# A graph-attention kernel: prologue and last super-tile reordered, one normalised tile in four moved to ScalarE

## What was changed

- x is loaded in 7 pieces (2, 2, 4, 4, 4, 8, 8 tiles) where it was 5 (4, 4, 8, 8, 8); the statistics are aggregated in 5 units, the last two groups together.
- The fourth tile of groups 0 to 3 is normalised by ScalarE, of groups 4 and 5 by GpSimd; VectorE keeps one tile of group 6 and three of group 7.
- ScalarE sums `ysum` and writes `square`, as VectorE did between two `g_low`.
- On TensorE the transposes `c_wide` stand behind the turn of group 4 and the transpose of `low` behind that of group 5; ScalarE's order in the prologue changes with them.
- The last super-tile does its last 6 blocks by quarters, where it was 4. Its fourth quarter is read by one reduction on VectorE (it was a copy on ScalarE and an addition). The sum with x moves from GpSimd to VectorE, which computes max(acc * rt + xm, xm). The last store is in three parts, the last of two tiles.

```diff
     G = T // GT
-    CHUNK = (1, 1, 2, 2, 2)
+    CHUNK = (2, 2, 4, 4, 4, 8, 8)
     C = len(CHUNK)
-    UNITS = ((0, 1), (1, 2), (2, 4), (4, 6), (6, 7), (7, 8))
+    UNITS = ((0, 1), (1, 2), (2, 4), (4, 6), (6, 8))
     ST = 8
...
     GB0 = 4
-    LOW_AT = 3
+    LOW_AT = 4
     LAST = 4
     LAST0 = 1
+    LAST_END = 6
     WARM = 30
...
-        DVE_TILES = [1, 1, 1, 1, 1, 1, 1, 3]
+        DVE_TILES = [0, 0, 0, 0, 0, 0, 1, 3]
+        ACT_TILES = [1, 1, 1, 1, 0, 0, 0, 0]
         RUN_GROUPS = 3
...
             for c in range(C):
-                b = slice(at * GT, (at + CHUNK[c]) * GT)
+                b = slice(at, at + CHUNK[c])
                 sp.dma_start(xs[:, b, :], x_v[:, b, :]).then_inc(x_in[c], 16)
...
                 sp.dma_start(ring[:, n % R, :], adjT[n]).then_inc(adj_in[n % R], 16)
-            for half in range(2):
-
-                sp.wait_ge(last_res, 2 * half + 2)
-                t = (S - 1) * ST + half * HB
-                sp.dma_start(out_v[:, t:t + HB, :], res[:, half * HB:(half + 1) * HB, :]).then_inc(last_out, 16)
+            for a, b in ((0, HB), (HB, HB + QB), (HB + QB, ST)):
+
+                sp.wait_ge(last_res, b // QB)
+                t = (S - 1) * ST
+                sp.dma_start(out_v[:, t + a:t + b, :], res[:, a:b, :]).then_inc(last_out, 16)
             general = chosen(sp)
-            sp.wait_ge(last_out, 32)
+            sp.wait_ge(last_out, 48)
             with sp.If(general == 1):
...
                     pool.wait_ge(xT_ready, g - XN + 1)
-                for k in range(GT - DVE_TILES[g]):
+                for k in range(GT - DVE_TILES[g] - ACT_TILES[g]):
                     t = g * GT + k
...
                 pool.wait_ge(out_done, s * 16 + 16)
-            pool.wait_ge(xm_ready, 1)
-            for k in range(4):
-
-                b = slice(k * QB, (k + 1) * QB)
-                pool.wait_ge(last_relu, k + 1)
-                nc.gpsimd.tensor_tensor(res[:, b, :], res[:, b, :], xm[:, b, :], ALU.add).then_inc(relu_x, 1)
             general = chosen(pool)
...
-                pool.wait_ge(last_out, 32)
+                pool.wait_ge(last_out, 48)
                 with pool.Fori(0, T) as t:
...
                 pe.wait_ge(xn_pool, g + 1)
-                pe.wait_ge(xn_dve, g + 1)
+                if DVE_TILES[g]:
+                    pe.wait_ge(xn_dve, len([k for k in range(g + 1) if DVE_TILES[k]]))
+                if ACT_TILES[g]:
+                    pe.wait_ge(xn_act, g + 1)
                 if g >= 2:
...
                     turn(g + 1)
+                if g == 3:
+
+                    pe.wait_ge(cq_ready, 1)
+                    c_wide(0)
+                    c_wide(1)
+                if g == LOW_AT:
+
+                    pe.wait_ge(low_ready, 1)
+                    pe.wait_ge(c_dve, 1)
+                    nc.tensor.transpose(ps[:, 7, 0:P], low[:, :].to_broadcast([P, P]), ident[:, :]).then_inc(low_turned, 1)
...
                     keep_warm(WARM_TURN[2])
-                if g == 2:
-
-                    pe.wait_ge(cq_ready, 1)
-                    c_wide(0)
-                    c_wide(1)
-                if g == LOW_AT:
-
-                    pe.wait_ge(low_ready, 1)
-                    pe.wait_ge(c_dve, 1)
-                    nc.tensor.transpose(ps[:, 7, 0:P], low[:, :].to_broadcast([P, P]),
-                                        ident[:, :]).then_inc(low_turned, 1)
...
-            def quarters(s, first):
+            def quarters(s, first, n):
                 for quarter in range(4):
-                    for jb in range(T - (LAST0 if first else LAST), T):
+                    for jb in range(T - n, T):
                         products(s, first, jb, range(quarter * QB, (quarter + 1) * QB), quarter == 3)
...
                         products(0, True, jb + k, range(half * HB, (half + 1) * HB), half == 1)
-            quarters(0, True)
-            with pe.Fori(1, S) as s:
-                for jb in range(0, T - LAST, GB):
+            quarters(0, True, LAST0)
+
+            def super_tile(s, n):
+
+                for jb in range(0, T - n, GB):
                     for half in range(2):
...
                             products(s, False, jb + k, range(half * HB, (half + 1) * HB), half == 1)
-                quarters(s, False)
+                quarters(s, False, n)
+
+            with pe.Fori(1, S - 1) as s:
+                super_tile(s, LAST)
+            super_tile(S - 1, LAST_END)
...
+            def normalise(g):
+
+                act.wait_ge(shift_ready, unit_of(g) + 1)
+                t = g * GT + GT - 1
+                nc.scalar.activation(xn[:, g % XN, GT - 1, :], xs[:, t, :], ACT.Identity, bias=shift[:, t:t + 1],
+                                     scale=rstd[:, t:t + 1]).then_inc(xn_act, 1)
+
             def rectify(g):
...
             deviations(0)
+            normalise(0)
             deviations(1)
+            normalise(1)
             rectify(0)
...
             rectify(1)
+            normalise(2)
+            normalise(3)
             read_h(0)
             deviations(3)
+            rectify(2)
             read_h(1)
...
             factors(slice(0, ST))
-            rectify(2)
+            rectify(3)
             deviations(4)
-            rectify(3)
             read_h(2)
-            deviations(5)
             rectify(4)
...
             g_high(3)
+
+            act.wait_ge(yT_ready, G)
+            nc.scalar.activation(ysum_in[:, :], ysum[:, 0:G], ACT.Identity, accum_out=ysum[:, G:G + 1]).then_inc(ysum_sum, 1)
             read_h(7)
+            act.wait_ge(ysum_sum, 1)
+            nc.scalar.copy(square[:, :], ysum[:, G:G + 1].to_broadcast([P, P])).then_inc(ysum_ready, 1)
             act.wait_ge(h_act, G)
...
             for k in range(4 + 1):
-                if k < 4:
+                if k < 3:
...
             def moments(g):
-                if g in first_of:
-
-                    dve.wait_ge(x_in[first_of.index(g)], 16)
                 for t in range(g * GT, (g + 1) * GT):
+                    if t in first_of:
+
+                        dve.wait_ge(x_in[first_of.index(t)], 16)
                     nc.vector.bn_stats(bst[:, t, :], xs[:, t, :]).then_inc(stats_step, 1)
...
             def normalise(g):
-
                 dve.wait_ge(rstd_ready, unit_of(g) + 1)
...
             shifts(0)
-            normalise(0)
             aggregate(1)
...
             shifts(1)
-            normalise(1)
             moments(3)
...
             shifts(2)
-            normalise(2)
             moments(5)
-            normalise(3)
             aggregate(3)
...
             shifts(3)
-            normalise(4)
+            moments(7)
             aggregate(4)
             split(1, slice(0, ST))
-            moments(7)
             shifts(4)
-            normalise(5)
-            aggregate(5)
             normalise(6)
-            shifts(5)
             dve.wait_ge(h_act, RUN_GROUPS)
...
             g_low(2)
-
-            dve.wait_ge(yT_ready, G)
-            step(nc.vector.reduce_sum(ysum[:, G:G + 1], ysum[:, 0:G], AX.X))
-            nc.vector.tensor_copy(square[:, :], ysum[:, G:G + 1].to_broadcast([P, P])).then_inc(ysum_ready, 1)
             g_low(3)
...
-                    dve.wait_ge(hi_copied, (S - 1) * 2 + k + 1)
-                    nc.vector.tensor_tensor(acc[:, b, :], acc[:, b, :], ps[:, b, D:2 * D],
-                                            ALU.add).then_inc(acc_ready, 1)
+                    if k < 3:
+                        dve.wait_ge(hi_copied, (S - 1) * 2 + k + 1)
+                        nc.vector.tensor_tensor(acc[:, b, :], acc[:, b, :], ps[:, b, D:2 * D],
+                                                ALU.add).then_inc(acc_ready, 1)
+                    else:
+                        dve.wait_ge(acc_done, S * 4)
+                        nc.vector.tensor_reduce(acc[:, b, :], ps[:, b, 0:2 * D].rearrange("p b (h d) -> p b d h", h=2),
+                                                AX.X, ALU.add).then_inc(acc_ready, 1)
                     dve.wait_ge(acc_ready, (S - 1) * 2 + k + 1)
...
                     dve.wait_ge(rt_ready, (S - 1) + k + 1)
-
                     if k == 0:
-                        dve.wait_ge(out_done, 16 * (S - 1))
+                        dve.wait_ge(xm_ready, 1)
                     for i in range(k * QB, (k + 1) * QB):
-                        last = nc.vector.tensor_scalar(res[:, i, :], acc[:, i, 0:F], rt[:, i:i + 1], 0.0,
-                                                       ALU.mult, ALU.max)
-                    last.then_inc(last_relu, 1)
+                        last = nc.vector.scalar_tensor_tensor(res[:, i, :], acc[:, i, 0:F], rt[:, i:i + 1], xm[:, i, :],
+                                                              ALU.mult, ALU.add)
+                    last.then_inc(last_sum, 1)
+                    dve.wait_ge(last_sum, k + 1)
+                    nc.vector.tensor_tensor(res[:, b, :], res[:, b, :], xm[:, b, :], ALU.max).then_inc(last_relu, 1)
```

(9 more changed lines are left out.)

## The program it belongs to

```python
def reference(x, adj, W, a):                 # x (4096, 128), adj (4096, 4096) int32 of 0 and 1
    h = jnp.maximum(_layernorm(x), 0.0)
    h = h @ W                                # W (128, 128)
    s1, s2 = h @ a[:128, 0], h @ a[128:, 0]
    e = jax.nn.leaky_relu(s1[:, None] + s2[None, :], negative_slope=0.2)
    attention = jax.nn.softmax(jnp.where(adj > 0, e, -9e15), axis=1)
    return x + jax.nn.elu(attention @ h)
```

## Where the time went without the edit

| what | us |
|---|---|
| median of 3 runs | 208.42 (208.12 to 208.54) |
| the profiled execution: its time, its span | 208.61, 206.9 |
| busy: TensorE, VectorE, ScalarE, GpSimd | 195.0, 191.8, 169.5, 18.7 |
| one block of weights on VectorE (L808) | 1.275 |
| one bank's product, high part, low part (L434, L437) | 0.273, 0.220 |
| VectorE's normalised tile (L725), GpSimd's (L317) | 0.34, 0.465 |
| VectorE: sum of `ysum` (L827), copy to `square` (L828), start of the instruction behind them | 0.15, 0.23, at 25.75 |
| ScalarE: one `g_high` (L547) | 0.39 |
| VectorE idle from 19.84 to 72.8 | none over 0.1 at a time |
| stretch 10 to 20: VectorE, ScalarE, TensorE busy | 8.89, 6.79, 8.37 |

### Profiler output for the unedited kernel

One profiled execution on the slowest core, in us unless ns is written; L12 is line 12 of the kernel. 1 busy time (PEld: TensorE's weight loads), 2 busy tenths in 40 slices (PEclk: granted clock), 3 DMA queues, 4 the chain that ended last, 5 costly groups with the idle time before them and its releaser, 6 DMA issues.

```text
span 206.9 us, 5892 instructions
## 1 busy us (share of the span) xinstructions
PE 195.0 (94%) x2251; PEld 179.0 (86%) x2251; DVE 191.8 (93%) x301; ACT 169.5 (82%) x273; POOL 18.7 (9%) x42
## 2 busy tenths in 40 slices
PE   6879899999999799999999999999999999999990
PEld 6769789999889699999999899999998999999980
DVE  1889999999999999999999799999996999999974
ACT  2367979999999889999565899999465999996652
POOL 1585012000000000001000000010000000010033
PEclk9999999999999999999999999999999999999997
DMA  6999977999999999999999999999999999997002
GB/s 149 370 418 418 419 291 253 389 392 399 415 420 412 420 416 422 416 418 416 329 401 419 417 420 420 420 420 373 360 418 419 420 421 420 420 418 195 1 0 103
DMA packets 20642, 74.83 MB, mean 362 GB/s; under 512 B 2436, under 2 KB 2704, under 8 KB 20368
## 3 DMA queue, kind: packets, MB, share of 16 engines
q1 hardware_dynamic: 19440, 69.74, 83.8%
q0 software_dynamic: 752, 4.73, 7.8%
q10 hardware_dynamic: 432, 0.13, 0.3%
HBM read 72.48 MB, written 3.68 MB: 368 GB/s over the span
## 4 chain that ended last, share of the span: by engine, by line
PE 66%; DVE 12%; DMA 9%; ACT 6%; issue 3%; POOL 2%; SPq 0%; DVEq 0%; POOLq 0%
PE ps L434 40%; PE ps L437 21%; DMA ring<-in_adjT 6%; DVE w L808 6%; PE ps L399 3%; ACT junk L557 3%; DMA xs<-in_x 3%; DVE gs L815 2%; POOL w L317 1%; ACT gs L547 1%; PE ps L362 1%; DVE acc L848 1%; ACT w L530 1%; PE ps L436 1%; DVE res L898 1%
## 5 line engine op out<-in xcount | busy, mean ns | idle before, releaser
L434 PE MATMUL ps<-gs,w 128*128 128x258 f16 x1024 | 173.7, 273 | 1.6 <-DVE acc L848 1.1
L437 PE MATMUL ps<-gs,w 128*128 128x129 f16 x1024 | 172.9, 220 | 0.0
L808 DVE SCALAR_TENSOR_TENSOR w<-cp,cqp,ring 128x1024 f32<-128x1024 f32 (+1 forms) x124 | 151.5, 1275 | 0.7 <-PE ps L437 0.5
L557 ACT ACTIVATE junk<-ring 128x2048 bf16<-128x2048 int32 x64 | 121.5, 1899 | 11.3 <-issue 10.0
L434 PEld LDWEIGHTS ps<-gs,w 128*128 128x128 f16 x1024 | 99.9, 98 | 15.7 <-DVE w L808 1.3
L437 PEld LDWEIGHTS ps<-gs,w 128*128 128x128 f16 x1024 | 100.0, 98 | 0.5
L332 POOL DMA_DIRECT2D out<-en x3 | 2.6, 879 | 147.4 <-DVEq L866 147.4
L557 ACT ACTIVATION_READ_ACCUMULATOR junk<-ring (+1 forms) x64 | 12.0, 187 | 0.0
L701 DVE BATCH_NORM_STATS2 bst<-xs 128x6 f32<-128x128 f32 x32 | 6.9, 277 | 4.7 <-DMA xs<-in_x 4.7
L547 ACT ACTIVATE gs<-hs,vf 128x129 f16<-128x129 f32 x32 | 11.2, 392 | 0.0
L815 DVE SCALAR_TENSOR_TENSOR gs<-hs,vf,gs 128x129 f16<-128x129 f32 x32 | 10.9, 344 | 0.0
(11 more groups left out here) (81 smaller groups left out, 73.3 us busy)
## 6 DMA issues: line engine op xcount, KB each, us to landing
ring<-in_adjT SPq DMA_DIRECT2D x128, 512.0 KB, 14.8
xs<-in_x SPq DMA_DIRECT2D x3, 512.0 KB, 6.4
cp<-c_scratch POOLq DMA_DIRECT2D x1, 1536.0 KB, 9.4
out<-in_x POOLq DMA_DIRECT2D x1, 1536.0 KB, 14.5
out<-en POOLq DMA_DIRECT2D x3, 512.0 KB, 8.5
xs<-in_x SPq DMA_DIRECT2D x2, 256.0 KB, 3.8
out<-res SPq DMA_DIRECT2D x2, 256.0 KB, 2.0
wT_sb<-in_wT ACTq DMA_DIRECT2D x1, 64.0 KB, 4.5
```

The source lines that it names most:

```text
L434: nc.tensor.matmul(ps[:, i, 0:2 * D], hi, gs[:, jb, :], start=(jb == 0), stop=False)
L437: last = nc.tensor.matmul(ps[:, i, 0:D], lo, gs[:, jb, 0:D], start=False, stop=(jb == T - 1))
L557: nc.scalar.activation(junk[:, pair % 2, :, :], ring[:, k:k + 2, :], ACT.Square, bias=-0.5, accum_out=bits[:, bass.ds(s * (T // 2) + pair, ...
L808: nc.vector.scalar_tensor_tensor(w[:, jb % WR, :], cp[:, bass.ds(s * SC, SC)], cqp[:, jb, 1:2], ring[:, jb % R, :], ALU.max, ALU.mult).the ...
```

## A guess before measuring

VectorE was taken to bound the first super-tile and TensorE's products the rest. From 208.42 us, 0.65 came off for the first super-tile and 0.4 for the closing chain: 207.4 us, range 206.7 to 208.1.

## On the chip

The kernel now needs 1.2% more time.

The kernel after takes 211.10 us (median of 6 runs, 210.57 to 211.53), the kernel before 208.48 us (208.12 to 208.75): a ratio of 1.0124, 95% interval 1.0105 to 1.0144. The profiled execution took 211.12 us with a span of 209.4 us, against 208.61 and 206.9 us. Forecast was 207.4 us.

What follows compares the result with a forecast made beforehand.

Steps and rivals of the forecast that it cites:

- VectorE limits the first super-tile; what starts or shortens its run moves the kernel: First super-tile: VectorE works without a gap from 19.84 until the low halves from 70.32; changes there together gain 0.65 us.
- the sum and the copy: Inside VectorE's run in the first super-tile: both leave VectorE, a gain of 0.33 us.
- the 0.15 us feared for ScalarE's lateness: First super-tile: ScalarE, with the sum and copy ahead of g_high(4), ends it just as VectorE asks; 0.15 us back.
- the gain at the start: Prologue: VectorE loses six normalised tiles, 1.8 us in all, of which 0.45 us is taken as gain.
- From there TensorE's products set the pace to the end: After VectorE adds the low halves from 70.32 on, TensorE is the limit; further gain only from the closing chain.
- The closing chain gains 0.4 us: Kernel's end: fourth quarter no longer waits 0.83 us for GpSimd, maximum costs about 0.42, last store smaller; 0.4 us gained.
- The strongest way to the other side: Late weights, closing steps piling up and ScalarE's additions together would give 209.0 us; chance of slower 0.07.
- late last weights: Last super-tile: TensorE wants them about 2.7 us sooner, near 195.0; VectorE has their first half at 194.90.
- closing steps piling up on VectorE: Closing chain: a part of the way to 209.0 us, with no size of its own.
- ScalarE's additions to the prologue: Prologue: they might delay the transposes; a part of the way to 209.0 us, with no size of its own.

## Looking back

### Why the prediction was wrong

The prediction had three parts: 0.65 us gained at the start, TensorE setting the pace from there to the end, and 0.4 us gained in the closing chain, together 207.4 us. The kernel took 211.10.

The main cause of the outcome is one that the prediction did not have at all: the change declares a 32-byte buffer ahead of the large ones and so moves the ring into which the adjacency matrix is loaded, with all the buffers around it, from a multiple of 256 bytes (byte 91648 of each partition for the ring) to 91680. With the full DMA engines as busy as before, the matrix came at 409 GB/s instead of 420. With that buffer declared last and nothing else changed, the rate was 419 GB/s again and the kernel took 208.03 us, 3.07 less, a ratio of 0.997 (0.9941 to 0.9998) to the kernel before timed beside it (208.77 us), where the changed kernel had 1.0124 (1.0105 to 1.0144). And the kernel before with nothing but an unused 32-byte buffer fell to 410 GB/s. With x loaded in five pieces as before, and the ring still off, the rate stayed at 408 and the kernel was slow (210.58 us). The 0.63 us between 208.03 and the forecast lie, by the traces, in the closing chain.

**"VectorE limits the first super-tile; what starts or shortens its run moves the kernel": right.** The first weights started 0.27 us earlier (19.57 against 19.84), where 0.45 was forecast; the run lost 0.34 us (0.33 forecast) with the sum and the copy gone to ScalarE; the 0.15 us feared for ScalarE's lateness did not come. The sum, 0.61 us, was forecast at 0.65; that it is so near is in part luck, as the gain at the start was too large by 0.18 and the fear by 0.15. The start also varies from one execution to the next: in the traces of the three other kernels with this prologue the first weights began at 19.47, 18.81 and 18.72.

**"From there TensorE's products set the pace to the end": this is the step that failed.** It held until far into the last super-tile, where VectorE still ran 0.6 us ahead. But the matrix stream already ran at the full rate of the DMA engines, and its end was the next limit: before the change ScalarE's last test of the matrix started at 192.04, with the slower stream it started at 195.01. VectorE waited 0.93 us for a block. The closing chain needs two things that hang on ScalarE's last test: `viol`, the check of the inputs, which VectorE computes ahead of it, was done at 198.50 instead of 196.65, and ScalarE's copy of the first quarter ended at 198.53; the chain started at 198.55. The page of before showed 415 to 422 GB/s in most slices between 52 and 186 us; a stream at its full rate for that long should have been priced as a rival limit, and nothing in the sum asked what the change does to it.

**"The closing chain gains 0.4 us": failed too, in sign.** The prediction followed only the fourth quarter, behind TensorE's last product. In the changed kernel VectorE works on all four quarters without a wait, and what was added (the maximum, 0.42 us for each quarter, and a scaling that grew from 0.48 to 0.61 for two tiles) lies on that path four times: 8.28 us from the first addition to the last sum, where it was 6.62. VectorE's busy time in it rose from 5.54 to 7.86 us, and only 0.66 us of idle time went. GpSimd's sum had cost the path once, for the last quarter only: it took 0.83 us, and VectorE was idle for 0.68 of them; for the other quarters it ran beside VectorE. The longer chain took 8.28, 8.27 and 8.27 us in three kernels whose TensorE started its last product at 202.42, 200.91 and 199.68 (the changed one, the one with the buffer last, and that one with four blocks by quarters), so it did not wait for TensorE. Before, the start waited for TensorE's first quarter and had 1.1 us of slack over `viol`; now, with six blocks by quarters, it starts as soon as `viol` and ScalarE's copy are done, so each delay of the last test passes to the end in full. So the traces explain why the same slow stream costs 0.4 us in the kernel before (209.17 against 208.77) and 3.07 us in the changed kernel. With the rate restored the start moved up by 2.61 us, to 195.94, and the end with it, to 204.21. Against the kernel before, the first super-tile was then 0.70 us ahead (69.62 against 70.32) and the end only 0.19 (204.21 against 204.40): the closing part gave back 0.5 us, where it was to gain 0.4.

**"The strongest way to the other side": two of its three parts came.** The first was late last weights: TensorE waited 0.22 us for their first half in the changed kernel and 0.15 with the buffer last, which it did not in the kernel before. The prediction set the need near 195.0, level with the weights. In the trace of before TensorE starts on them at 196.76, 26 pairs of products before its end, so that 2.7 us sooner is 194.1. With the buffer last, at the full rate, the first half of the last weights came 0.70 us earlier (193.46 against 194.16) and TensorE's last product only 0.13 (200.91 against 201.04); the end of the kernel did not hang on it, as the closing chain took up the fourth quarter at 201.54. The second was closing steps piling up on VectorE: the 8.28 us. The third, ScalarE's additions to the prologue, did no harm. The prediction priced the three together at 209.0 us and gave "slower" a chance of 0.07; the moved ring was in none of them.

That the six blocks are not a loss by themselves was measured: with the buffer last and four blocks by quarters the kernel took 209.54 us, 1.5 more than with six; in its trace the long closing chain starts later (196.41 against 195.94).

Not settled: whether the changed kernel with the ring off and four blocks would lose less than it does with six; that pair wasn't tried, and the account of how slack absorbs the slow stream rests on the traces of the kernels named.

### What to carry to other kernels

A new buffer is also a change of every address behind it: put small ones behind the large ones, or pad, so that what a full DMA stream writes keeps its alignment, and look at GB/s in a steady stretch when a kernel changes its time for no reason in the diff. If one engine closes several quarters in a row without a gap, add up its work over all of them and ask what starts the first; the chain behind the last product is not the path. And where DMA stands at its full rate over a long stretch, it is a second limit right behind the first: write down how late its last block may land.

### What the hardware showed

Rows of 4 KB a partition written by DMA into SBUF at a start 32, 128 or 224 bytes past a multiple of 256 came at 410 GB/s, at a multiple of 256 (here also of 512) at 420, all with the DMA share at 1.03. The loss of 2.4% was the same at all three distances. Whether 256 bytes or 512 are needed isn't told apart here. In each of these kernels the buffers behind the new one moved together with the ring, so that it is the ring's own address that counts is not shown by itself; VectorE's weights, whose buffers moved as well, took the same time (1277 against 1275 ns).

The Trainium skill (DMA: Bandwidth & Descriptors, How a descriptor splits into AXI transactions) says that a descriptor that does not start at a multiple of 256 bytes has its first transaction start at the boundary below, with the unused bytes costing as well. That there is a cost at all agrees with these runs. By the page's count, 129, 132 and 135 beats in place of 128, the rates would be 417, 407 and 398 GB/s, an estimate; the runs have 410 at all three distances, and the measurement decides: how far past the boundary the row began did not count. That it was the one extra unit is a reading that fits and is not shown.
